# Spreading own-row rounds of a graph network by a line less the window ends, in place of a falling curve

## The edit

The table of rounds is worked out as 1 + 4/3 (h+1) - 0.64 e, with e the number of window ends up to the end of half block h, held between 0 and 49. It is as before at least the number of ended tiles, and zero ahead of the start. As this line can fall from one half block to the next, the copy of the table out of PSUM becomes a scan with a running maximum. The number of rounds, of products and of gathers is the same.

```diff
--- before.py
+++ after.py
@@ -62,8 +62,8 @@
     assert DW * (-(-CCOLS // CB) + 1) <= BATCH_BITS
     XL = 2 + -(-(T - 2) // 8)
     SORT_GAP = 3600
-    ROUND_HALVES = 62
-    assert MOST < 2 ** 15 and ROUND_HALVES + (SLOTS // HR) * B0MAX < NW
+    ROUNDS_PER_HALF, ROUNDS_PER_END = 4 / 3, 0.64
+    assert MOST < 2 ** 15 and NW + 1 < P
     COUNT_BLOCKS = DW // 2
     BATCHES, AHEAD = 4, 2
     assert BATCHES == 2 * AHEAD
@@ -691,12 +691,6 @@
             v.tensor_scalar(half_last[:, :], iota_s[:, 0:1], float(HR), float(HR - 1), ALU.mult, ALU.add)
             link(v.tensor_tensor(rooted_f[:, 0:1], iota_s[:, 0:1], first_f[:, 1:2], ALU.subtract))
             v.tensor_scalar(rooted_f[:, 1:2], rooted_f[:, 0:1], 0.0, float(T), ALU.is_ge, ALU.mult)
-            link(v.tensor_scalar(rooted_f[:, 0:1], rooted_f[:, 0:1], -1.0 / ROUND_HALVES, 1.0 - 1.0 / ROUND_HALVES,
-                                 ALU.mult, ALU.add))
-            link(v.tensor_scalar(rooted_f[:, 0:1], rooted_f[:, 0:1], 0.0, None, ALU.max))
-            link(v.tensor_tensor(rooted_f[:, 0:1], rooted_f[:, 0:1], rooted_f[:, 0:1], ALU.mult))
-            link(v.tensor_scalar(rooted_i[:, :], rooted_f[:, 0:1], -float(T), float(T), ALU.mult, ALU.add))
-            link(v.tensor_copy(rooted_w[:, 1:2], rooted_i[:, :]))
             link(v.tensor_scalar(end_g[:, :], grp_s[:, :], first_f[:, 0:1], float(REAL - 1), ALU.max, ALU.min))
             v.tensor_copy(end_at[0:1, 0:WT], end_g[0:1, :])
             v.tensor_copy(end_at[0:1, WT:WT + 1], end_g[0:1, 0:1])
@@ -708,6 +702,11 @@
                             accum_out=ended_h[:, :])
             link(v.tensor_scalar(pick[:, SB + 1, 0:T], end_g[:, :].rearrange("p (t h) -> p t h", h=2)[:, :, 1],
                                  half_last[:, :], 0.0, ALU.is_le, ALU.add, accum_out=ended_t[:, :]))
+            link(v.tensor_scalar(rooted_w[:, 0:1], rooted_f[:, 0:1], ROUNDS_PER_HALF, 1.0 + ROUNDS_PER_HALF,
+                                 ALU.mult, ALU.add))
+            link(v.scalar_tensor_tensor(rooted_w[:, 0:1], ended_h[:, :], -ROUNDS_PER_END, rooted_w[:, 0:1], ALU.mult, ALU.add))
+            link(v.tensor_scalar(rooted_i[:, :], rooted_w[:, 0:1], 0.0, float(T), ALU.max, ALU.min))
+            link(v.tensor_copy(rooted_w[:, 1:2], rooted_i[:, :]))
             link(v.tensor_tensor(rooted_w[:, 0:1], ended_t[:, :], rooted_w[:, 1:2], ALU.max))
             v.tensor_tensor(rooted_w[:, 0:1], rooted_w[:, 0:1], rooted_f[:, 1:2], ALU.min).then_inc(S["ended_made"], 1)
 
@@ -720,7 +719,7 @@
 
                 dve.wait_ge(S["ended_ps"], 1)
                 v.tensor_copy(ended[0:1, 1:1 + NG], hist_ps[0:1, 0:NG])
-                v.tensor_copy(rooted[0:1, 1:2 + NW], aggT_ps[0:1, 0:1 + NW])
+                v.tensor_tensor_scan(rooted[0:1, 1:2 + NW], ones[0:1, 0:1 + NW], aggT_ps[0:1, 0:1 + NW], 0.0, ALU.mult, ALU.max)
                 v.tensor_copy(halves[0:1, 1:2 + NW], aggT_ps[0:1, P:P + 1 + NW])
                 v.tensor_copy(ended_f[0:1, :], hist_ps[0:1, 0:SB * P]).then_inc(S["ended_copied"], 1)
```

## The computation

```python
x1 = layernorm(x + gcn(x))                       # layer 0: D^-1/2 (A + I) D^-1/2 x W0 + b0, plus t_emb @ Wt + bt
def sage(x, Wl, Wr, b):                          # layers 1 and 2
    mean = segment_sum(x[src], dst, 6250) / maximum(count(dst), 1)
    return mean @ Wl.T + x @ Wr.T + b
h = relu(sage(x1, Wl1, Wr1, b1))
out = layernorm(x1 + sage(h, Wl2, Wr2, b2))
```

## Baseline

| | before |
|---|---|
| time, median of 3 | 2886.27 us (2882.48 to 2888.83) |
| profiled execution, time | 2885.13 us |
| its span | 2883.4 us |
| TensorE (PE) busy | 2596.7 us, 90% |
| GpSimd (POOL) busy | 1951.1 us, 68% |
| VectorE (DVE) busy | 1148.3 us, 40% |
| ScalarE (ACT) busy | 551.8 us, 19% |
| chain that ended last | PE 63%, issue 13%, POOL 11%, DMA 9% |

### One profiled run, no edit

One profiled execution on the slowest core, in us unless ns is written; L12 is line 12 of the kernel. 1 busy time (PEld: TensorE's weight loads), 2 busy tenths in 40 slices (PEclk: granted clock), 3 DMA queues, 4 the chain that ended last, 5 costly groups with the idle time before them and its releaser, 6 DMA issues.

```text
span 2883.4 us, 54697 instructions
## 1 busy us (share of the span) xinstructions
PE 2596.7 (90%) x9822; PEld 969.5 (34%) x9823; DVE 1148.3 (40%) x2471; ACT 551.8 (19%) x1265; POOL 1951.1 (68%) x2042
## 2 busy tenths in 40 slices
PE   7566778899999989999999999998999999998998
PEld 6422222222233333333333333333333333332333
DVE  8653444344455541222233333442223333444444
ACT  0200111122222221111121122221111221222222
POOL 1077777777777736667777777764666777777774
PEclk9997898999999999999999999999999999999999
DMA  5576777888888857677788888876767777777775
GB/s 200 182 206 198 206 213 217 245 247 245 267 254 252 250 156 211 203 218 233 243 248 255 254 252 253 253 243 216 218 197 214 230 233 235 234 235 231 229 232 168
DMA packets 230235, 654.19 MB, mean 227 GB/s; under 512 B 39294, under 2 KB 40912, under 8 KB 230182
## 3 DMA queue, kind: packets, MB, share of 16 engines
q0 software_dynamic: 161280, 528.61, 62.5%
q1 hardware_dynamic: 46356, 84.02, 8.1%
q10 hardware_dynamic: 22578, 41.30, 4.2%
HBM read 602.43 MB, written 52.15 MB: 227 GB/s over the span
## 4 chain that ended last, share of the span: by engine, by line
PE 63%; issue 13%; POOL 11%; DMA 9%; DVE 2%; DVEq 1%; ACT 0%; POOLq 0%; SPq 0%; ACTq 0%
PE sum_ps L1339 28%; PE prod_ps L1333 13%; PE root_ps L1350 11%; POOL raw L559 10%; PE dense_ps L1366 4%; DMA raw<-rows,idx_ring 4%; DMA raw<-table,idx_ring 3%; PE aggT_ps L1324 1%; PE selfT_ps L1384 1%; PE root_ps L1221 1%; DMA selfbuf<-rows 1%; DMA table<-stage 1%; PE sum_ps L1344 1%; PE root_ps L1281 1%; DVE oh_hi L611 0%
## 5 line engine op out<-in xcount | busy, mean ns | idle before, releaser
L559 POOL DMA_INDIRECT raw<-rows,idx_ring x1344 | 1278.2, 951 | 559.4 <-issue 451.8
L1339 PE MATMUL sum_ps<-raw,oh 128*64 128x512 f32 x4032 | 1005.9, 619 | 102.5 <-DMA raw<-table,idx_ring 38.1
L559 POOL DMA_INDIRECT raw<-table,idx_ring x672 | 663.1, 987 | 255.2 <-issue 236.0
L1333 PE MATMUL prod_ps<-W_left,aggT 128*128 128x512 f32 x1176 | 550.2, 611 | 20.2 <-issue 9.7
L1339 PEld LDWEIGHTS sum_ps<-raw,oh 128*64 128x64 f32 x4032 | 271.4, 140 | 698.8 <-issue 697.4
L940 DVE TENSOR_TENSOR oh<-iota_ps,dst_rel 128x512 f32<-128x512 f32 x253 | 174.9, 691 | 627.1 <-PE sum_ps L1339 594.1
L1350 PE MATMUL root_ps<-W_right,selfT 128*128 128x512 f32 x784 | 367.0, 611 | 24.8 <-issue 13.3
L1098 ACT ACTIVATE half_sum<-sum_ps 64x512 f32<-64x512 f32 x294 | 174.4, 593 | 920.9 <-PE sum_ps L1344 837.8
L1339 PE MATMUL sum_ps<-raw,oh_next 128*64 128x512 f32 x1176 | 319.4, 622 | 0.3 <-issue 0.3
L1333 PEld LDWEIGHTS prod_ps<-W_left,aggT 128*128 128x128 f32 x1176 | 216.6, 194 | 241.3 <-issue 231.8
L1350 PEld LDWEIGHTS root_ps<-W_right,selfT 128*128 128x128 f32 x784 | 142.6, 192 | 239.8 <-issue 224.7
(11 more groups left out here) (215 smaller groups left out, 1399.9 us busy)
## 6 DMA issues: line engine op xcount, KB each, us to landing
selfbuf<-rows ACTq DMA_DIRECT2D x101, 256.0 KB
raw<-rows,idx_ring POOLq DMA_INDIRECT x1344, 3.7
selfbuf<-table ACTq DMA_DIRECT2D x50, 256.0 KB
rows<-X SPq DMA_DIRECT2D x49, 256.0 KB
rows<-hbuf SPq DMA_DIRECT2D x49, 256.0 KB
X<-rows SPq DMA_DIRECT2D x49, 256.0 KB, 4.6
out<-X SPq DMA_DIRECT2D x48, 256.0 KB
table<-stage SPq DMA_DIRECT2D x21, 512.0 KB, 4.5
```

The lines of the kernel that those rows point to most:

```text
L559: nc.gpsimd.indirect_dma_start(out=raw[:, n, j, :], out_offset=None, in_=tables[L][:, :], in_offset=bass.IndirectOffsetOnAxis(ap=idx_ring[ ...
L1333: last = mm(product(L, t1), aggT[:, k * P:(k + 1) * P], W[0][:, k, :], start=(k == 0), stop=(k == KD - 1))
L1339: return mm(sum_ps[j * H:(j + 1) * H, bank:bank + D], of[:, j, :], raw[:, n, j, :], start=fresh, stop=False, skip_group_check=True)
```

## On the chip

Faster: a run takes 1.8% less time than it did.

The kernel after takes 2833.39 us (median of 5, 2828.9 to 2834.62) against 2886.27 us before: a ratio of 0.9818, 95% interval 0.9806 to 0.983. That is 53 us less; 24 were forecast, and the time lies outside the range of 2850 to 2877 us. The profiled execution has a span of 2827.1 us against 2883.4.

What follows compares the result with a forecast made beforehand. It took TensorE to bound the first half of layers 1 and 2 and the gathers the rest; 14 us in each layer, 28, less about 4 gave 24 saved: 2886 - 24 = 2862 us, range 2850 to 2877.

Steps and rivals of the forecast that it cites:

- Which engine sets the pace where: Layers 1 and 2: first half of each bound by TensorE, the rest by the gathers, with TensorE partly idle.
- floor for the gathers: In each layer: 84 half blocks of eight gathers at 1.22 us each need 823 us, under the 870 or so taken.
- How many rounds move: Per layer: about 36 rounds done at half block 40 in place of 43; last at about 68 in place of 56.
- the size of the gain, 14 us per layer less 2: Layers 1 and 2: TensorE idle time from 1560 to 1740 us, 14 us per layer, 28 less about 4 in all.
- The idle time of the last 100 to 150 us of a layer stays: End of each layer: TensorE's idle time there is not filled, as no rounds reach it.
- the 4 us set aside for uneven rounds: Both layers: about 4 us lost to rounds and window ends falling unevenly with both engines near their limit.
- The way to the slower side: Later rounds' own-row loads delay gathers; twelve or so displaced rounds cost over 1 us each, to 2900 us; slower 0.04.
- The VectorE work added before the layers: Before the layers: the few VectorE operations added cost below 1 us.

## Afterwards

### Why the direction was right and the size half of the truth

The main cause of the gain: in the first 40 of the 84 half blocks (eight gathers each) of the layers 1 and 2 TensorE was the slower engine, and the new table takes five own-row rounds (from 43 to 38) out of them; each holds TensorE for 4.92 us. TensorE's busy time in that stretch fell by 28.6 us in layer 1 (429.8 to 401.1) and 27.7 in layer 2, with its idle time as before. The stretch fell from 442.8 to 413.9 us in layer 1 and by 28 us in layer 2, and the second half of each layer took the five rounds for nothing. The first 40 half blocks of both layers together gave 57 us, beside 53 between the medians and 56 between the profiled spans. With the own-row product cut to a quarter, so that TensorE is no longer the slower engine, both tables took 2812.4 us: no other cost separates them.

**Which engine sets the pace where.** The prediction had the early half bound by TensorE and the rest by the gathers. Right. With the own-row product of the kernel before cut to one of its four matmuls, the early half ran at the gathers' pace of 10.0 us per half block with all early rounds in place, and GpSimd's wait for TensorE between 1080 and 1320 us fell with the change from 39.2 to 9.3 us. The prediction's floor for the gathers was somewhat low: counting 49 gathers in 60 us gave 1.22 us each and 823 us for a layer, where the timeline has one every 1.25 us, 840 us for 84 half blocks.

**How many rounds move.** It said six or so, from 43 to 36 at half block 40. The traces show 43 and 38. The last round was forecast at half block 68 in place of 56 and came at 63 in place of 54. These misses are small, and the sum did not use the count: it priced the idle time and not the rounds.

**The step that failed: the size of the gain, 14 us per layer less 2.** The prediction took the gain to be the idle time of TensorE in three stretches of 60 us (3.3, 2.7 and 7.9 us) that the later rounds could fill. The term measured 29 and 28 us. The gain is not the room but the work that leaves the bound stretch, as long as the room holds it: 5 rounds at 4.92 us are 24.6 us. The price of a round could have been read from the timeline of the kernel before. Of the 3 to 4 us beyond the 24.6, the cause is not settled: in the kernel before the granted clock was 0.83 between 1080 and 1100 us, 3.4 us of full-speed time, and 1.00 after; and second rounds in one half block, which wait 0.7 us, fell from six to three, but the idle time as a whole did not fall. Three other tables confirm the price by crowding a stretch. With the old curve held to one round per half block, 20 rounds in place of 15 in the half blocks 20 to 40 cost 24.0 us over the kernel before; with a line of 3/4 round per half block and no term for window ends, 15 in place of 9 between 40 and 60 cost 29.0 us over the kernel after; with a slope of 1.2 in place of 4/3, ten in place of two in the last 23 half blocks cost 39.7 us over it. That is 4.8 to 5.0 us for each round.

**And the room was nearly twice what was counted.** "The idle time of the last 100 to 150 us of a layer stays, as no rounds reach it" was wrong. The kernel before, end of layer 1:

```profile
1740.00:1800.00 60.00, 56.39 (x206) 19.42 (x205) 20.82 (x47) 12.15 (x23) 45.37 (x49) 0.92 0.82 252
1800.00:1860.00 60.00, 57.00 (x223) 20.11 (x222) 26.00 (x61) 14.45 (x27) 45.38 (x49) 1.00 0.82 256
1860.00:1920.00 60.00, 55.53 (x214) 18.94 (x212) 21.91 (x52) 12.15 (x23) 45.38 (x49) 1.00 0.83 255
```

and the kernel after:

```profile
1740.00:1800.00 60.00, 56.39 (x223) 19.15 (x219) 23.74 (x55) 13.40 (x26) 45.41 (x48) 1.00 0.82 258
1800.00:1860.00 60.00, 58.21 (x215) 20.45 (x217) 23.80 (x55) 13.35 (x25) 45.38 (x48) 0.97 0.82 256
1860.00:1920.00 60.00, 58.90 (x230) 20.45 (x224) 24.92 (x60) 14.27 (x26) 39.73 (x42) 1.00 0.80 245
```

TensorE idles 11.1 us there before and 6.5 after, though the last round is done at 1727 us. Between the starts of the half blocks 60 and 83, marked by VectorE's building of their one-hot matrices, it idles 18.7 us before and 6.4 after, and that stretch took 6.3 us less with two rounds more, while the one from 40 to 60 took 3.6 us more. This fits a TensorE that comes out of the crowded stretch with its slots (the eight buffers that the gathers fill) full and works the queue off in the tail; the slots themselves were not read. Over 1500 to 1920 us its idle time fell from 25.9 to 7.8 us, by 18 us. The rest of the 24.6 us fits, in layer 1, the granted clock: a row below 1.00 is a mean over time at 2.4 GHz and time at 1.2 GHz. In the stretches from 1560 to 1800 us it was 0.97, 0.97, 0.99 and 0.92 before, which with 60 us each is 9 us of full-speed time lost; after it is below 1.00 only once, 0.97 from 1800 to 1860, or 1.8 us. The fall to 0.92 follows the stretch in which TensorE was idle for 7.9 us. That the clock gave back these 7 us was read from the rows and not tested alone. In layer 2 there is no such difference: TensorE's idle time from half block 40 to 83 fell there by 20 us, from 29.7 to 9.5, and the other 4 to 5 of the 24.6 us are not explained. The Trainium skill, TensorE: Matmul & The Clock Gate, section "HAM oscillation — how this bites in real kernels", says that gaps in which TensorE waits for data let its clock fall back to half rate. The rows of layer 1 agree: between 1680 and 1740 us TensorE waited 7.1 us for gathers, in five waits of up to 2.5 us, and the mean clock of the next 60 us was 0.92.

**Why the busy shares misled.** A stretch in which TensorE is busy for 57 of 60 us looked nearly as full where the gathers bound it as where TensorE did (57.28 us between 1620 and 1680, 57.96 between 1200 and 1260). What told them apart was GpSimd: 49 gathers against 41, and its waits for TensorE. The prediction used this to say who is bound, and then went back to the busy time for the size.

**Losses that were feared.** A loss like the 4 us set aside for uneven rounds came: the stretch from 20 to 40 rose by 6.5 and 4.8 us with 15 rounds before and after. The first 20 half blocks fell by 35.6 and 32.6 us, and 29 and 28 are what is left. TensorE was as busy between 20 and 40 (202.3 and 203.0 us in layer 1) but idled 6.7 us in place of 0.8. What makes it idle was not tried; with a line of 1.28 rounds per half block less 0.59 per window end, one round fewer by half block 40, the rise was gone and came up again between 40 and 60. The way to the slower side, that loads of later rounds delay the gathers, did not come: with the five rounds more, the second half ran at the gathers' pace. Too far a shift does end on that side, but through TensorE: with a slope of 1.2, eight rounds too many in the last 23 half blocks gave 2892.8 us.

**What the parts are worth.** The running maximum did nothing for these targets (2831.3 us without it). The term for window ends is one way to the right distribution, and not the only one: the old curve over 80 half blocks in place of 62 took 2829.07 us, while the line with 3/4 and no such term took 2874.71. The VectorE work added before the layers does not show: the first half block of layer 1 began at 1070.0 us in place of 1066.2, but over all profiled kernels that start lies between 1063.7 and 1073.4 us with either kind of table.

### What to carry to other kernels

When work moves out of a stretch where engine X is the limit, the gain is near the count moved times X's time for one, read start to start in a timeline (24.6 us reckoned so here, 28 and 29 measured); idle time elsewhere only caps it, and the cap must be summed over everything behind the move, the tail that a queue reaches included. To tell which of two nearly full engines is the limit, look at the other one's rate and waits rather than at the busy share. A schedule of optional work wants each stretch to hold just what the steady engine leaves free: here two quite different formulas with nearly the same counts gave the same time, and the counts of rounds done at half blocks 20, 40 and 60 said nearly all.

### What the runs showed of the hardware

GpSimd's indirect gathers of 256 KB had a ceiling of their own: one every 1.25 us (0.95 us busy and 0.30 us between), whether TensorE was busy for 60.00 of 60 us (1500 to 1560 us after the change, 49 gathers) or for 54.12 (1200 to 1260 us of the kernel before with the own-row product cut, 49 gathers), with the DMA engines busy for 0.82 of the time in both. The Trainium skill, Perfetto Trace Analysis, section "DMA Instruction — SWDGE (GPSIMD)", says that the profiled end of such an instruction is the end of making its descriptors, not of moving the data. This trace agrees: the record lasts 0.946 us in the median, and the data land 3.7 us after the issue (median).

Less work for TensorE can come with a lower clock and still a shorter time: with the own-row product cut, the mean granted clock was 0.951 and 0.949 in place of 0.972 and 0.975, at 2812.4 us in place of 2886.3 and 2833.4. In these runs the lower clock cost little or nothing, as the gathers set the pace: between 1200 and 1260 us of the kernel before with the cut it was 0.96, and GpSimd still issued its 49 gathers.
